# Two expert routers with the gate weights stationary and the logits turned by transposes, and the first router's one-hot work as three wide operations

### What does this kernel compute?

```python
# first mixture
h = _rms(x, ff_ln_w)
logits = h @ wg                               # 256 features -> 16 experts
topv, topi = jax.lax.top_k(logits, 4)
gate = jax.nn.softmax(topv, -1)
weights = jnp.zeros_like(logits).at[bidx, sidx, topi].set(gate)
a = silu(einsum('bsd,edh->bseh', h, w1)) * einsum('bsd,edh->bseh', h, w3)
y = einsum('bseh,ehd->bsed', a, w2)
moe = einsum('bsed,bse->bsd', y, weights)
# second mixture
logits = x @ gate_weight.T                    # 256 features -> 32 experts
probs = softmax(logits)
topv, topi = jax.lax.top_k(probs, 8)
...
```

### Which lines change?

Both routers: the gate weights become the stationary operand (rounded part and rest side by side, 32 columns for 16 experts, 64 for 32), and 512 tokens of hT the moving one. Each half of the tokens takes four matmuls into a bank of its own (5 and 6), so a router has 8 matmuls, not 32. ScalarE copies each half to `by_expert`, and 8 transposes on TensorE put the logits in bank 4 where and as they were before. In the second mixture ScalarE makes these copies between the splits of the first two weight blocks.

First mixture only: the split of the gate weights is moved ahead of the norm's result in VectorE's order, and the one-hot work, which was 1 copy, 8 comparisons, 8 products and 1 sum after both silu products of step 0, becomes 1 copy and 1 comparison (over all 8 tiles) ahead of these products, 1 product between them and 1 sum behind them.

```diff
-def router_logits(pe, bank, i, hT, w):
+def router_logits(pe, bank, c, hT, w):
     experts = w.shape[-1]
-    both = bank[:, i * 2 * experts:(i + 1) * 2 * experts]
-    of_tile = slice(i * P, (i + 1) * P)
-    pe.matmul(both, hT[:, 0, 0, of_tile], w[:, :, 0, :], start=True, stop=False)
+    both, first = bank[0:2 * experts, :], bank[0:experts, :]
+    of_chunk = slice(c * BANK, (c + 1) * BANK)
+    pe.matmul(both, w[:, 0, :, :].rearrange("p r e -> p (r e)"), hT[:, 0, 0, of_chunk], start=True, stop=False)
     for k in range(KD):
-        pe.matmul(both[:, 0:experts], hT[:, 1, k, of_tile], w[:, 0, k, :], start=False, stop=False)
+        pe.matmul(first, w[:, k, 0, :], hT[:, 1, k, of_chunk], start=False, stop=False)
     for k in range(1, KD):
-        mm = pe.matmul(both, hT[:, 0, k, of_tile], w[:, :, k, :], start=False, stop=k == KD - 1)
+        mm = pe.matmul(both, w[:, k, :, :].rearrange("p r e -> p (r e)"), hT[:, 0, k, of_chunk], start=False, stop=k == KD - 1)
     return mm
+
+
+def turned_logits(pe, bank, c, by_expert, ident):
+    wide = by_expert.shape[0]
+    for i in range(c * BANK // P, (c + 1) * BANK // P):
+        tr = pe.transpose(bank[:, i * wide:(i + 1) * wide], by_expert[:, i * P:(i + 1) * P], ident[0:wide, 0:wide])
+    return tr
...
# mixture_top4, TensorE
-                for i in range(TILES):
-                    if i % 2 == 0:
-                        pe.wait_ge(s_hT_rest, KD * (i // 2 + 1))
-                    mm = router_logits(pe, ps[:, 4, :], i, hT, wg)
+                for c in range(CPE):
+                    pe.wait_ge(s_hT_rest, KD * TILES // 2 // CPE * (c + 1))
+                    router_logits(pe, ps[:, 5 + c, :], c, hT, wg).then_inc(s_experts_ps, 1)
+                for c in range(CPE):
+                    pe.wait_ge(s_experts, c + 1)
+                    mm = turned_logits(pe, ps[:, 4, :], c, by_expert, ident)
                 mm.then_inc(s_logits_ps, 1)
...
# mixture_top4, ScalarE
+                for c in range(CPE):
+                    act.wait_ge(s_experts_ps, c + 1)
+                    act.activation(by_expert[:, c * CHUNK:(c + 1) * CHUNK], ps[0:2 * C_EXPERTS, 5 + c, :], ACT.Copy).then_inc(s_experts, 1)
...
# mixture_top4, VectorE
-                vector_rmsnorm(dve, rms, lambda i: h[:, last + i, :], lambda i: h[:, last + i, :], BATCH - 1)
+                rmsnorm_square(dve, rms, lambda i: h[:, last + i, :], BATCH - 1)
                 dve.wait_ge(m.s_c_gate, 16)
-                dve.tensor_copy(wg[:, 0], m.c_wg[:, :, :]).then_inc(s_wg, 1)
+                dve.tensor_copy(wg[:, :, 0], m.c_wg[:, :, :]).then_inc(s_wg, 1)
                 dve.wait_ge(s_wg, 1)
-                dve.tensor_tensor(wg[:, 1], m.c_wg[:, :, :], wg[:, 0].bitcast(F32), ALU.subtract).then_inc(s_wg, 1)
+                dve.tensor_tensor(wg[:, :, 1], m.c_wg[:, :, :], wg[:, :, 0].bitcast(F32), ALU.subtract).then_inc(s_wg, 1)
+                rmsnorm_result(dve, rms, lambda i: h[:, last + i, :], lambda i: h[:, last + i, :], BATCH - 1)
...
+                dve.wait_ge(s_top, 2 * TILES)
+                dve.tensor_copy(named[:, :, :], idx[:, :, 0:C_TOP]).then_inc(s_hot, 1)
                 dve.wait_ge(s_z, 2)
...
-                products(0, 0)
-                dve.wait_ge(s_top, 2 * TILES)
-
-                vector_one_hot_sum(dve, t, m, "c", idx[:, :, 0:C_TOP], ez, (s_gates, 3), C_EXPERTS, C_TOP, gate[:, :, :], s_acc)
+                dve.wait_ge(s_hot, 1)
+                dve.tensor_tensor(same[:, :, :, :], named[:, :, :].unsqueeze(2).to_broadcast(slots),
+                                  const(m, "expert")[:, 0:C_EXPERTS].unsqueeze(1).unsqueeze(3).to_broadcast(slots), ALU.is_equal)\
+                    .then_inc(s_hot, 1)
+                product(0, 0, 0)
+                dve.wait_ge(s_gates, 3)
+                dve.wait_ge(s_hot, 2)
+                dve.tensor_tensor(same[:, :, :, :], same[:, :, :, :], ez[:, :, :].unsqueeze(2).to_broadcast(slots), ALU.mult)\
+                    .then_inc(s_hot, 1)
+                product(0, 0, 1)
+                dve.wait_ge(s_hot, 3)
+                dve.tensor_reduce(gate[:, :, :], same[:, :, :, :], AX.X, ALU.add).then_inc(s_acc, 8)
                 dve.wait_ge(s_acc, 8)
...
# mixture_top8, TensorE
+                for c in range(CHUNKS):
+                    pe.wait_ge(s_hT_rest, TILES // 2 // CHUNKS * (c + 1))
+                    router_logits(pe, ps[:, 5 + c, :], c, hT, gateT).then_inc(s_experts_ps, 1)
+                for c in range(CHUNKS):
+                    pe.wait_ge(s_experts, c + 1)
+                    mm = turned_logits(pe, ps[:, 4, :], c, by_expert, ident)
...
# mixture_top8, ScalarE
                 split_block(0)
+                for c in range(CHUNKS):
+                    act.wait_ge(s_experts_ps, c + 1)
+                    act.activation(by_expert[:, c * CHUNK:(c + 1) * CHUNK], ps[0:2 * E_EXPERTS, 5 + c, :], ACT.Copy).then_inc(s_experts, 1)
                 split_block(1)
```

More of the change, by code:

```diff
@@ L1302, in mixture_top4 @@
         hT = t.sb("c_hT", [P, 2, KD, TOK], F32R)
-        wg = t.sb("c_wg_parts", [P, 2, KD, C_EXPERTS], F32R)
+        wg = t.sb("c_wg_parts", [P, KD, 2, C_EXPERTS], F32R)
+        by_expert = t.sb("c_by_expert", [2 * C_EXPERTS, TOK])
         w = t.sb("c_w_parts", [P, BODY, 2, 3, KD, DIM], F32R)
@@ L1310, in mixture_top4 @@
         gate = t.sb("c_gate", [P, TILES, C_EXPERTS])
+        named, same = t.sb("c_named", [P, TILES, C_TOP]), t.sb("c_same", [P, TILES, C_EXPERTS, C_TOP])
         sil = t.sb("c_sil", [P, 2, KH, CHUNK])
@@ L1313, in mixture_top4 @@
         act_in = t.sb("c_act", [P, 2, 2, KH, CHUNK], F32R)
-        (s_hT_ps, s_hT, s_hT_rest, s_wg, s_logits_ps, s_logits, s_top, s_z, s_gates, s_w, s_w_rest, s_up, s_sil, s_hid,
+        (s_hT_ps, s_hT, s_hT_rest, s_wg, s_experts_ps, s_experts, s_logits_ps, s_logits, s_top, s_hot, s_z, s_gates, s_w, s_w_rest, s_up, s_sil, s_hid,
          s_act, s_act_rest, s_down, s_acc) = (
             t.sem("c_" + s) for s in (
-                "hT_ps", "hT", "hT_rest", "wg", "logits_ps", "logits", "top", "z", "gates", "w", "w_rest", "up", "sil", "hid",
+                "hT_ps", "hT", "hT_rest", "wg", "experts_ps", "experts", "logits_ps", "logits", "top", "hot", "z", "gates", "w", "w_rest", "up", "sil", "hid",
                 "act", "act_rest", "down", "acc"))
@@ L1447, in _, with product @@
                 dve.tensor_tensor(logits[:, :, :], parts[:, :, 0, :], logits[:, :, :], ALU.add).then_inc(s_logits, 1)
+                def product(turn, n, a):
+                    dve.wait_ge(s_sil, (turn * STEPS + n) * KH + a + 1)
+                    dve.tensor_tensor(hidden[:, n % 2, a, :], sil[:, n % 2, a, :], ps[:, 2 * a + 1, :], ALU.mult).then_inc(s_hid, 1)
                 def products(turn, n):
                     for a in range(KH):
-                        dve.wait_ge(s_sil, (turn * STEPS + n) * KH + a + 1)
-                        dve.tensor_tensor(hidden[:, n % 2, a, :], sil[:, n % 2, a, :], ps[:, 2 * a + 1, :], ALU.mult).then_inc(s_hid, 1)
+                        product(turn, n, a)
+                slots = [P, TILES, C_EXPERTS, C_TOP]
                 dve.wait_ge(s_hT_rest, KD * TILES // 2)
@@ L1922, in mixture_top8 @@
         hT = t.sb("e_hT", [P, 2, KD, TOK], F32R)
-        gateT = t.sb("e_gateT", [P, 2, KD, E_EXPERTS], F32R)
+        gateT = t.sb("e_gateT", [P, KD, 2, E_EXPERTS], F32R)
+        by_expert = t.sb("e_by_expert", [2 * E_EXPERTS, TOK])
         logits = t.sb("e_logits", [P, TILES, E_EXPERTS])
@@ L1940, in mixture_top8 @@
         sums = t.sb("e_sums", [P, CHUNKS, KD, CHUNK])
-        (s_hT_ps, s_hT, s_hT_rest, s_gateT, s_logits_ps, s_r, s_z, s_top, s_hot, s_weight, s_wT_ps, s_wT, s_w, s_w_rest, s_up,
+        (s_hT_ps, s_hT, s_hT_rest, s_gateT, s_experts_ps, s_experts, s_logits_ps, s_r, s_z, s_top, s_hot, s_weight, s_wT_ps, s_wT, s_w, s_w_rest, s_up,
          s_sil, s_hid, s_gated, s_act, s_act_rest, s_down, s_sums, s_sums_odd, s_turned, s_x) = (
             t.sem("e_" + s) for s in (
-                "hT_ps", "hT", "hT_rest", "gateT", "logits_ps", "r", "z", "top", "hot", "weight", "wT_ps", "wT", "w", "w_rest",
+                "hT_ps", "hT", "hT_rest", "gateT", "experts_ps", "experts", "logits_ps", "r", "z", "top", "hot", "weight", "wT_ps", "wT", "w", "w_rest",
                 "up", "sil", "hid", "gated", "act", "act_rest", "down", "sums", "sums_odd", "turned", "x"))
@@ L2118, in _ @@
                 dve.wait_ge(m.s_e_gate, 32)
-                dve.tensor_copy(gateT[:, 0], m.e_gate[:, :, :]).then_inc(s_gateT, 1)
+                dve.tensor_copy(gateT[:, :, 0], m.e_gate[:, :, :]).then_inc(s_gateT, 1)
                 dve.wait_ge(s_gateT, 1)
-                dve.tensor_tensor(gateT[:, 1], m.e_gate[:, :, :], gateT[:, 0].bitcast(F32), ALU.subtract).then_inc(s_gateT, 1)
+                dve.tensor_tensor(gateT[:, :, 1], m.e_gate[:, :, :], gateT[:, :, 0].bitcast(F32), ALU.subtract).then_inc(s_gateT, 1)
                 for g in range(TILES // 2):
```

### What did one profiled run look like?

The page is one execution under the profiler, slowest core; times in us unless marked ns, Lnnn a source line. Parts: engine busy times, 40 slices in busy tenths (PEclk is TensorE's granted clock), DMA queues, the critical chain, the costliest instruction groups (busy, mean ns, idle before and its releaser), DMA issues. The chain is left out here.

```text
span 1317.0 us, 22637 instructions
## 1 busy us (share of the span) xinstructions
PE 1227.2 (93%) x7864; PEld 990.0 (75%) x7864; DVE 730.1 (55%) x2182; ACT 666.6 (51%) x1668; POOL 534.9 (41%) x507
## 2 busy tenths in 40 slices
PE   5799987999999999789999999979999998999998
PEld 4676654667676676578888888778998887788885
DVE  5477644757757566453333333656666666533337
ACT  3676653656566566434444443356655653333333
POOL 3310005555545544225555555223232322555546
PEclk9999997899999999889999999999999998999999
DMA  7011101000000000331111110000000002333423
GB/s 246 21 36 30 33 13 49 1 1 1 1 1 1 1 1 1 107 102 48 48 48 48 48 48 1 21 2 1 1 1 1 1 1 84 112 112 112 121 72 96
DMA packets 43328, 55.27 MB, mean 42 GB/s; under 512 B 6592, under 2 KB 36032, under 8 KB 42976
## 3 DMA queue, kind: packets, MB, share of 16 engines
q1 hardware_dynamic: 43232, 54.03, 13.6%
HBM read 48.64 MB, written 1.18 MB: 38 GB/s over the span
## 5 line engine op out<-in xcount | busy, mean ns | idle before, releaser
L106 PE MATMUL ps<-c_hT,c_w_parts 128*128 128x512 f32 x768 | 181.1, 392 | 0.6 <-DVEq L1455 0.6
L106 PEld LDWEIGHTS ps<-c_hT,c_w_parts 128*128 128x128 f32 x768 | 143.0, 189 | 29.0 <-issue 0.7
L106 PE MATMUL ps<-e_hT,e_up 128*128 128x512 f32 x576 | 140.4, 397 | 0.0
L1511 POOL TENSOR_TENSOR c_act<-c_hidden,c_act 128x512 fp32r<-128x512 f32 x64 | 81.6, 1297 | 131.1 <-ACT c_act L1411 131.1
L1887 POOL TENSOR_TENSOR d_prob<-d_prob,d_inv 128x512 f32<-128x512 f32 x64 | 66.7, 1042 | 161.3 <-DVE d_inv L1831 161.1
L106 PEld LDWEIGHTS ps<-e_hT,e_up 128*128 128x128 f32 x576 | 109.4, 190 | 24.9 <-DVE e_hidden L2130 0.3
L1245 POOL TENSOR_TENSOR b_prob<-b_prob,b_inv 128x256 f32<-128x256 f32 (+1 forms) x128 | 103.7, 831 | 43.6 <-DVE b_inv L1110 43.5
L1193 ACT ACTIVATE b_prob<-b_prob,b_nmax 128x128 f32<-128x128 f32 (+1 forms) x256 | 112.9, 445 | 8.2 <-DVE b_nmax L1121 8.0
L1408 ACT ACTIVATE c_sil<-ps 128x512 f32<-128x512 f32 x64 | 38.3, 598 | 135.3 <-PE ps L106 135.3
L1752 ACT ACTIVATE d_prob<-d_prob,d_nmax 128x256 f32<-128x256 f32 x128 | 64.2, 502 | 83.2 <-DVE d_nmax L1826 83.2
L1451 DVE TENSOR_TENSOR c_hidden<-c_sil,ps 128x512 f32<-128x512 f32 x64 | 44.0, 688 | 110.8 <-ACT c_sil L1408 110.5
(11 more groups left out here) (328 smaller groups left out, 2814.9 us busy)
## 6 DMA issues: line engine op xcount, KB each, us to landing
c_w<-in_L_ffn_w SPq DMA_DIRECT2D x48, 256.0 KB, 3.0
e_raw<-in_e_blocks SPq DMA_DIRECT2D x24, 384.0 KB, 3.1
e_spread<-e_weights SPq DMA_DIRECT2D x16, 384.0 KB, 4.3
a_kz<-a_kT SPq DMA_DIRECT2D x128, 32.0 KB, 1.8
e_spread<-e_weights SPq DMA_DIRECT2D x16, 256.0 KB, 4.1
wq<-in_L_ffn_wq SPq DMA_DIRECT2D x1, 2048.0 KB, 11.6
wo<-in_L_ffn_wo SPq DMA_DIRECT2D x1, 2048.0 KB, 17.0
wq<-in_L_xattn_Wq SPq DMA_DIRECT2D x1, 2048.0 KB, 11.7
```

What stands on the lines that cost most here:

```text
L106: mm = pe.matmul(out, lhsT[a], rhs[b], start=start and n == 0, stop=stop and n == len(terms) - 1)
L1511: pool.tensor_tensor(act_in[:, n % 2, 1, a, :], hidden[:, n % 2, a, :], act_in[:, n % 2, 0, a, :].bitcast(F32), ALU.subtract).then_inc(s_a ...
```

### What were the times without the change?

| | before |
|---|---|
| median of 3 runs | 1319.66 us (1317.47 to 1319.74) |
| the profiled execution | 1318.73 us, span 1317.0 us |
| mean granted TensorE clock | 0.978 |
| TensorE matmul busy | 1227.2 us (93%), 7864 matmuls |
| VectorE busy | 730.1 us (55%), 2182 instructions |
| ScalarE busy | 666.6 us (51%), 1668 instructions |
| GpSimd busy | 534.9 us (41%), 507 instructions |

### What was predicted before the run?

The prediction took TensorE to bound both mixtures. Its gains, 4.6 + 1.5 + 2.3 + 0.2 = 8.6 us, gave 1311.0 us, with a range of 1307.5 to 1315.0 us.

### Did it help?

New time over old: 0.9906, so faster.

| | before | changed |
|---|---|---|
| median of 9 runs | 1319.66 us (1317.47 to 1323.11) | 1307.82 us (1303.16 to 1312.76) |
| ratio | | 0.9906, 95% interval 0.9892 to 0.9919 |
| the profiled execution | 1318.73 us, span 1317.0 us | 1308.23 us, span 1306.4 us |
| mean granted TensorE clock | 0.978 | 0.983 |
| TensorE matmul busy, matmuls | 1227.2 us, 7864 | 1218.4 us, 7832 |

The kernel is 11.8 us faster by the medians, and 12.4 us (10.7 to 14.3) by the ratio: 1319.66 x (1 - 0.9906). The gains of the experiments are given in the same way, each from the ratio to runs of the kernel before that were made beside it.

What follows compares the result with a forecast made beforehand.

Steps and rivals of the forecast that it cites:

- The 4.61 us of waiting would go: First mixture, before the first down: TensorE's wait for the one-hot sum disappears, 4.6 us less.
- 1.5 us more, as the clock would stay up behind it: First mixture, behind that wait: most of the work stays at 2.4 GHz instead of 1.2 GHz, 1.5 us less.
- The first router would gain 2.3 us: First mixture's router: logits, and the first up with them, come at 560.3 instead of 562.59, 2.3 us less.
- The second router would gain 0.2 us: Second mixture's router: matmuls, copy's wait and transposes take 4 to 5.5 us instead of 5.1, taken as 0.2 us less.
- The sum, 8.6 us, with 1307.5 us as the lower end of the range: Whole kernel: four gains total 8.6 us, giving 1311.0 us, range 1307.5 to 1315.0 us.
- That a matmul with few stationary columns might cost four times as much: Rival, both routers: 16 to 64 stationary columns cost fourfold, adding 7.5 us, kernel 1322.6 us; slower given chance 0.03.

### Why the kernel became faster, and by more than was said

**The main cause of the outcome is the one-hot work of the first mixture, off TensorE's path.** Before, TensorE stood still for 4.61 us ahead of its first down, until VectorE had the gates, and then ran this down's 24 matmuls at half clock for most of the time (4.47 us). Two rows of the kernel before show where the gates were:

```profile
572.96 5.51 DVE L1268 TENSOR_TENSOR c_same<-c_named,consts 128x64 f32<-128x64 f32 x8
...
578.39 1.16 DVE L1275 TENSOR_TENSOR c_same<-c_same,c_ez 128x64 f32<-128x64 f32 x8
```

The eight comparisons, of 64 elements each, took 5.51 us, and began while GpSimd worked; the eight products, after it was done, took 1.16. Single instructions of the same trace show what held the comparisons up:

```profile
572.84 1.30 POOL L1511 TENSOR_TENSOR c_act<-c_hidden,c_act 128x512 fp32r<-128x512 f32 x1
572.96 1.27 DVE L1268 TENSOR_TENSOR c_same<-c_named,consts 128x64 f32<-128x64 f32 x1
574.11 1.29 POOL L1505 TENSOR_TENSOR c_w_parts<-c_w,c_w_parts 128x512 fp32r<-128x512 f32 x1
574.15 1.33 DVE L1268 TENSOR_TENSOR c_same<-c_named,consts 128x64 f32<-128x64 f32 x1
...
575.36 1.26 POOL L1505 TENSOR_TENSOR c_w_parts<-c_w,c_w_parts 128x512 fp32r<-128x512 f32 x1
575.40 1.31 DVE L1268 TENSOR_TENSOR c_same<-c_named,consts 128x64 f32<-128x64 f32 x1
```

Each of the first four comparisons began just behind the start of a GpSimd instruction and ended 0.1 us after that instruction had: 1.27 to 1.33 us for work that takes 0.21 us alone. The last four, from 577.85 on, took 0.21 us each, one starting every 0.14 us. So the mean of 0.69 us is a mean of two kinds: beside GpSimd, VectorE got through one comparison per GpSimd instruction. With the one-hot work alone changed, the wait was gone, the down took 2.99 us, and the kernel took 1312.61 us, 0.9942 of before (0.9926 to 0.9959), or 7.7 us (5.4 to 9.8) of the 12.4. Of the waiting time about 3.2 us hung on the number of operations (made wide and left in their old place, they left a wait of 1.44 us), the rest on their running before GpSimd starts. The Trainium skill, "GPSIMD Engine Reference", section "1. Specifications", says that GpSimd's interfaces to SBUF are shared with VectorE, and that there is contention with VectorE's instructions that have two SBUF inputs or run in a two-port performance mode. The traces agree: the comparison over all tiles, with two SBUF inputs, took 0.69 us with GpSimd idle and 1.73 us beside it, while the silu product, which has one operand in PSUM, took 0.69 us in both cases.

**Point by point.**

- *The 4.61 us of waiting would go*: right. The gates came 3.3 us ahead of the first down.
- *1.5 us more, as the clock would stay up behind it*: right. The down went from 4.47 to 2.99 us, both in the changed kernel and with the one-hot work alone. The 6.1 us of both steps lie inside the 5.4 to 9.8 us measured for the one-hot work alone.
- *The first router would gain 2.3 us*: nearly, by the trace. Its matmuls ran at half clock at 0.43 us each, as estimated, and the first up came 2.7 us earlier. The times say less. With the first router alone put back the kernel took 1310.32 us, 2.5 us more by the ratios, with 2.8 us of noise to either side. With the first router alone changed it took 1318.64 us, 0.9995 of before (0.9985 to 1.0004), at most 2.0 us less. In that kernel's profile the first ups ran longer at half clock (13.91 us for 48 matmuls instead of 12.70), and so did the first down behind its wait (5.10 us instead of 4.47). The first of these was of that execution, as the changed kernel runs the same router and ups, in 12.48 us. The second cannot come where the wait is gone. Whether the first router is worth less by itself than with the rest was not settled.
- *The second router would gain 0.2 us*: this is the step that failed, by 2.2 us as measured alone and 2.8 as profiled. It was costed by TensorE's time in the router alone, 4 to 5.5 us instead of 5.1, and with a clock left at half speed as it was. In the changed kernel the clock stayed up, and the new router took 3.3 us; with half clock for most of it, in the profile of the kernel with the first router put back, it took 4.6, as forecast. The old router ran at 0.45 us a tile before its clock fell, 3.6 us for all eight, so the new shape by itself saves about 0.3 us at full clock. The first up started 1.1 us earlier. The larger part came behind the router: the first two ups ran at 2.4 GHz. Before, the second silu came 16.9 us after the stage's start, now 14.0, and the stage is 3.0 us shorter. With this router alone changed the kernel took 1316.82 us, 0.9982 of before (0.9973 to 0.9992), 2.4 us less (1.1 to 3.6). The new router does not rule the low clock out: in the profile of the kernel with the first router put back it fell for 3.4 us in the second router, and the second silu came after 15.3 us; with the old router and nothing added it came after 16.9 to 18.5. What the clock is worth by itself was tried by keeping the old router and adding 15 matmuls of 512 columns before and in it, whose output nothing reads. The clock stayed at 2.4 GHz, the second silu followed the first up after 5.8 us instead of 7.6, as in the changed kernel, and the kernel took 0.9989 of before (0.9980 to 0.9999) with more work: 1.4 us less, only just clear of the noise.
- *The sum, 8.6 us, with 1307.5 us as the lower end of the range*: too small; 12.4 us less is 1307.3 us. The profiled parts are 4.6 + 1.5 + 2.7 + 3.0 = 11.8, and 0.4 more between the start of the first up and that of the first down (48 matmuls in 12.48 us instead of 12.70, and the down following without a gap). Another 1.3 us appeared between the end of the first down and the second mixture. Two stretches show them, of before and of the changed kernel, both at the start of the stage between the mixtures:

```profile
835.00:870.00 35.00, 29.77 (x181) 24.04 (x179) 25.77 (x64) 17.38 (x34) 4.71 (x4) 0.90 0.10 21
```

```profile
837.00:872.00 35.00, 29.26 (x211) 26.48 (x209) 25.14 (x69) 21.41 (x50) 8.87 (x8) 0.95 0.04 10
```

  The clock there averaged 0.90 before and 0.95 after, which is about 7 and 3.5 us at half clock (35 us x 0.10 x 2 and x 0.05 x 2). The forecast had no term for this, as no line of this stage was changed. In the three profiled kernels with the first mixture as before the clock was 0.90 there each time, in the five with the first mixture changed 0.95 or 1.00. That hints at the changed first mixture as the cause, but it is one profile of each kernel, and no run tested it. The part ahead of the first mixture, unchanged too, was 2.9 us longer in the changed kernel's profile than in the one of before, and 1.2 to 2.3 us longer in those of the other kernels, so the 10.6 us between the two profiles are less than the 11.8 us between the medians.
- *That a matmul with few stationary columns might cost four times as much* (the 1.06 us of this rival stands in no row): it did not. With 16 or 32 columns it took 0.43 us at half clock, and in the second router, with 32 or 64, 0.23 us at full clock, the price of an up matmul.

On the clock the Trainium skill, "TensorE: Matmul & The Clock Gate", section "What's actually happening", says that the throttled state is the default and that activity releases it. The old router with 15 matmuls added agrees: with more work the clock stayed at 2.4 GHz. The busy time in the profile does not show which clock was granted: in the old router TensorE was busy for 3.00 of 3.00 us, with 16 matmuls of 32 and 64 columns, at 1.2 GHz, while in the changed kernel's second router it was busy for 3.00 of 3.30 us at 2.4 GHz.

### What carries over to other kernels?

Where one operand of a product is tiny, make it the stationary one: 8 matmuls of 512 columns and 8 small transposes took less time than 32 narrow ones (3.3 us instead of 5.0 in the second router, most of it by the clock), and the ups behind them ran at full clock in all three profiles of the new second router, and in none of the four of the old one with nothing added. TensorE can be busy in every row and still have lost its clock, so cost a narrow prologue together with the first wide matmuls behind it. And small VectorE operations with two inputs in SBUF that all must end before TensorE goes on belong into the time before GpSimd starts, as few and as wide as they can be.

### What did the runs show of the hardware that was not expected?

- A VectorE operation that began beside a GpSimd instruction ended 0.03 to 0.1 us after it when it was small: comparisons of 64 elements took 1.27 to 1.33 us, and 0.21 us alone; a cast of 32 elements took 1.29 us and 0.18. With 512 elements it went on for 0.56 us more after GpSimd's instruction had ended (1.73 us for the comparison, 1.58 for the product, 0.69 alone), and GpSimd's next instruction took 1.75 us instead of 1.25 to 1.29. So the price goes by the operation much more than by the element. A reduction with one SBUF input took 0.68 us beside GpSimd as well.
- A wait of 1.44 us of TensorE left the clock at 2.4 GHz for the matmuls behind it (2.99 us for 24), a wait of 4.6 us did not, in four profiles (4.43 to 5.10 us).
- The same matmuls behind the same router ran at half clock for longer in one execution than in another: the 48 matmuls of the first ups took 12.48 us in the changed kernel, and 13.91 us with the first router alone changed.
- The changed kernel's nine runs spread over 9.6 us (1303.16 to 1312.76), with mean granted clocks of 0.978 to 0.986, where those of before spread over 5.6 us. The clock's changes differ from run to run, and a single profile is read with that in mind.
